# Forward cosine transform by unit in four column strips, with three turned buffers and a nine-slot ring

### What is the reference?

```python
v = jnp.moveaxis(x, -1, -3)                       # x is group_norm of the image
v = jnp.einsum('kn,bcxn->bcxk', D, v)             # cosine transform along each row
v = jnp.fft.rfft(v, axis=-2, norm='ortho')
vt = v[..., :32, :32]                             # 32 x 32 modes are kept
vt = jnp.einsum('ijab,ejab->eiab', R, vt)         # mixing matrices R (32,32,32,32), complex
spec = zeros.at[..., :32, :32].set(vt)
u = jnp.fft.irfft(spec, n=nX, axis=-2, norm='ortho')
u = jnp.einsum('kn,bcxk->bcxn', D, u)
return jax.nn.relu(moveaxis(u, -3, -1) + x @ W.T + b)
```

### What does the change do?

`columns` now treats one unit at a time. Each of the unit's four lines is a matmul of 128 columns to its own strip of 32 output partitions; the units of a PSUM bank stand side by side in its columns, where the lines did before. The constant `k_rowf` is reordered to match, and the copy to `rowspec` takes all partitions and, for the last bank, half the columns. The groups are gone, and with them the two turned buffers that phases 2 and 3 had in the memory of `conv_in`. Those two places are ring slots now, from the second pass of mixing on: slots were 5, 7, 7, 9 in the four passes and are 5, 9, 9, 9.

```diff
--- before.py
+++ after.py
@@ -55,12 +55,11 @@
 RING = 5
 POOL_MASKS = tuple(range(4, UNITS))
 MASK_LAG = 3
-R_ALIAS = 2
+R_ALIAS = 4
 SHIFT_RING = RING + 3
 MATRICES_AFTER = 8
 X1_AHEAD = 9
 TOUT = 3
-T_ALIAS = 2
 PHASES = 6
 
 
@@ -81,17 +80,17 @@
     dctj = dct.reshape(MODES, 2, HALF).transpose(2, 1, 0)
 
     rowf = np.zeros((4, 2, 4, QG, 2, 4, 4, 8))
-    for g in range(4):
+    for l4 in range(4):
         for s2 in range(2):
-            for l4 in range(4):
+            for g in range(4):
                 for sh in range(2):
                     line = 16 * (2 * sh + s2) + 4 * g + l4
                     if line < LINES:
                         for i in range(QG):
                             w = wave[:, :, QG * line + i].reshape(2, 4, 8)
-                            rowf[g, s2, l4, i, sh, :, 0] = -w[1]
-                            rowf[g, s2, l4, i, sh, :, 1] = w[0]
-                            rowf[g, s2, l4, i, sh, :, 2] = w[1]
+                            rowf[l4, s2, g, i, sh, :, 0] = -w[1]
+                            rowf[l4, s2, g, i, sh, :, 1] = w[0]
+                            rowf[l4, s2, g, i, sh, :, 2] = w[1]
 
 
     inv = wave * np.where(n == 0, 1.0, 2.0)[None, :, None]
@@ -141,7 +140,7 @@
 
         ring = [sb(f"ring{i}", [P, RSET]) for i in range(RING)]
         rbuf = [t[:, :] for t in ring] + [conv_in[:, 2 * RSET * i:2 * RSET * (i + 1)].bitcast(f32)
-                                         for i in range(R_ALIAS + T_ALIAS)]
+                                         for i in range(R_ALIAS)]
         rset = [t.rearrange("p (g w m) -> p g w m", g=4, w=2) for t in rbuf]
         stat = sb("stat", [P, 2, SETS, 4, 32])
         rowspec = sb("rowspec", [P, 4, BANK])
@@ -153,8 +152,6 @@
         moved = [t[:, 0:UN] for t in ring]
         moved += [masked[:, 0:UN]] + [ubuf[0][:, t, :, :].rearrange("p r c -> p (r c)")[:, 0:UN] for t in range(2)]
         tout = [sb(f"tout{i}", [HALF, 2, BANK]) for i in range(TOUT)]
-        for i in range(R_ALIAS, R_ALIAS + T_ALIAS):
-            tout.append(conv_in[0:HALF, 2 * RSET * i:2 * RSET * (i + 1)].bitcast(f32).rearrange("p (h m) -> p h m", h=2))
         junk = [sb(f"junk{i}", [P, UN], bf16) for i in range(2)]
         tables = {}
         packed = {}
@@ -269,7 +266,7 @@
         def r_slot(at):
 
 
-            return at % SETS % (RING, RING + R_ALIAS, RING + R_ALIAS, RING + R_ALIAS + T_ALIAS)[at // SETS]
+            return at % SETS % (RING if at < SETS else RING + R_ALIAS)
 
         def r_before(at):
 
@@ -404,10 +401,8 @@
                         pool.wait_ge(side_full, use_spec(before // SETS, MIX + before % SETS // 4) + 1)
                 elif at < SETS:
                     pool.wait_ge(shift_added, UNITS * NB)
-                elif at < 3 * SETS:
+                else:
                     pool.wait_ge(main_full, 2 * UNITS)
-                else:
-                    pool.wait_ge(cols_done, len(GROUPS))
                 nc.gpsimd.dma_start(rbuf[slot], ins["R"][k // 2, :, s]).then_inc(r_in[slot], 16)
 
             nc.gpsimd.memset(conv_in[:], 1.0)
@@ -534,18 +529,16 @@
                                                    con["k_ident"])
                     last.then_inc(a_full, 1)
 
-            group_ends = [units[-1] for units in GROUPS]
-
-            def columns(group):
-
-                units = GROUPS[group]
-                if units[0] % UNITS % 4 == 0 and group > 0:
-                    pe.wait_ge(rowspec_full, rowspec_no(units[0] - 1) + 1)
-                pe.wait_ge(a_copied, 2 * units[-1] + 2)
+            def columns(u):
+
+                g = u % UNITS % 4
+                if g == 0 and u > 0:
+                    pe.wait_ge(rowspec_full, rowspec_no(u - 1) + 1)
+                pe.wait_ge(a_copied, 2 * u + 2)
                 for h in range(2):
-                    for u in units:
-                        g = u % UNITS % 4
-                        last = nc.tensor.matmul(vps[32 * g:32 * g + 32, :], con["k_dctj"][:, h, :], tout[t_slot(u)][:, h, :],
+                    for l in range(UL):
+                        last = nc.tensor.matmul(vps[32 * l:32 * l + 32, P * g:P * (g + 1)], con["k_dctj"][:, h, :],
+                                                tout[u % TOUT][:, h, P * l:P * (l + 1)],
                                                 start=(h == 0), stop=(h == 1), skip_group_check=True)
                 last.then_inc(cols_done, 1)
 
@@ -625,8 +618,8 @@
                         turn(u - 1)
                     if mixing:
                         mix(k, sets + 1)
-                    if u - 2 in group_ends:
-                        columns(group_ends.index(u - 2))
+                    if 2 <= u <= 4 * UNITS + 1:
+                        columns(u - 2)
                     if mixing:
                         mix(k, sets + 2)
                         mix(k, sets + 3)
@@ -673,9 +666,9 @@
             def copy_turned(u):
                 for h in range(2):
                     act.wait_ge(a_full, 2 * u + h + 1)
-                    if h == 0 and t_before(u) is not None:
-                        act.wait_ge(cols_done, group_of(t_before(u)) + 1)
-                    nc.scalar.activation(tout[t_slot(u)][:, h, :], aps[h][0:HALF, :], ACT.Copy).then_inc(a_copied, 1)
+                    if h == 0 and u >= TOUT:
+                        act.wait_ge(cols_done, u - TOUT + 1)
+                    nc.scalar.activation(tout[u % TOUT][:, h, :], aps[h][0:HALF, :], ACT.Copy).then_inc(a_copied, 1)
 
             def square(u):
                 ph, n = divmod(u, UNITS)
@@ -685,12 +678,12 @@
                 take(image[ph % 2][:, UN * n:UN * (n + 1)], ACT.Square, {"bias": nk[ph][:]}, csq[ph][:, n:n + 1])
 
             def copy_columns(u):
-                act.wait_ge(cols_done, group_of(u) + 1)
+                act.wait_ge(cols_done, u + 1)
                 ph, s = divmod(rowspec_no(u), 4)
                 if s == 0 and ph > 0:
                     act.wait_ge(rows_turned, 2 * ph)
-                rows = P if s < 3 else 64
-                nc.scalar.activation(rowspec[0:rows, s, :], vps[0:rows, :], ACT.Copy).then_inc(rowspec_full, 1)
+                wide = BANK if s < 3 else BANK // 2
+                nc.scalar.activation(rowspec[:, s, 0:wide], vps[:, 0:wide], ACT.Copy).then_inc(rowspec_full, 1)
 
             root(0)
             lower(0)
@@ -1076,24 +1069,6 @@
 
 
 
-GROUPS = [(u, u + 1) for u in range(0, 2 * UNITS, 2)]
-GROUPS += [tuple(range(UNITS * ph + n, UNITS * ph + min(n + 4, UNITS))) for ph in (2, 3) for n in range(0, UNITS, 4)]
-
-
-def group_of(u):
-    return next(i for i, units in enumerate(GROUPS) if u in units)
-
-
-def t_slot(u):
-
-    return u % TOUT if u < 2 * UNITS else (u - 2 * UNITS) % (TOUT + T_ALIAS)
-
-
-def t_before(u):
-
-    return max((v for v in range(u) if t_slot(v) == t_slot(u)), default=None)
-
-
 def rowspec_no(u):
 
     return 4 * (u // UNITS) + u % UNITS // 4
```

### What did one profiled run look like?

One profiled execution on the slowest core, in us unless ns is written; L12 is line 12 of the kernel. 1 busy time (PEld: TensorE's weight loads), 2 busy tenths in 40 slices (PEclk: granted clock), 3 DMA queues, 4 the chain that ended last, 5 costly groups with the idle time before them and its releaser, 6 DMA issues.

```text
span 494.7 us, 8294 instructions; the slowest of 8 cores (482.7 to 494.7 us)
## 1 busy us (share of the span) xinstructions
PE 384.0 (78%) x2792; PEld 218.4 (44%) x2792; DVE 276.2 (56%) x537; ACT 167.0 (34%) x323; POOL 99.5 (20%) x136
## 2 busy tenths in 40 slices
PE   0010006949787998899999999999999978699996
PEld 0010003524443554556556566555665435465553
DVE  3847965469674883454565443566444458336433
ACT  0039743725444452244534243534344200000000
POOL 9005600658830002120002120001120001100000
PEclk9999997878999998899999999999999979879999
DMA  7996994395556129863004863003964522942444
GB/s 212 326 329 205 301 304 100 70 302 171 149 152 175 40 47 285 251 185 115 1 2 128 257 176 124 1 1 95 286 150 153 143 91 89 319 154 111 185 161 176
DMA packets 22680, 80.65 MB, mean 163 GB/s; under 512 B 3312, under 2 KB 3440, under 8 KB 22640
## 3 DMA queue, kind: packets, MB, share of 16 engines
q0 software_dynamic: 11456, 46.41, 32.5%
q1 hardware_dynamic: 11184, 33.72, 20.9%
HBM read 60.73 MB, written 12.85 MB: 149 GB/s over the span
## 4 chain that ended last, share of the span: by engine, by line
PE 52%; DMA 19%; issue 10%; DVE 7%; POOL 7%; SPq 2%; ACT 1%; DVEq 0%; POOLq 0%; ACTq 0%
PE main L509 16%; PE main L518 9%; DMA ring<-in_R 9%; PE aps L533 6%; DMA image<-in_x 5%; PE side L590 4%; PE vps L548 4%; DMA ring<-in_x,start 3%; PE side L569 3%; PE side L576 3%; PE main L484 3%; POOL ring L378 3%; PE main L495 2%; DMA conv_in<-conv_in 2%; SPq L333 2%
## 5 line engine op out<-in xcount | busy, mean ns | idle before, releaser
L509 PE MATMUL main<-image,wnorm 128*128 128x448 f32 x224 | 99.4, 567 | 0.0
L678 ACT ACTIVATE tout<-aps 112x512 f32<-112x512 f32 x92 | 49.9, 593 | 118.0 <-PE aps L533 114.4
L411 POOL DMA_DIRECT2D ring<-in_R x50 | 27.4, 553 | 211.5 <-PE side L590 209.1
L533 PE MATMUL aps<-slate,image 128*112 128x128 f32 x448 | 61.5, 282 | 10.0 <-DVE image L902 10.0
L533 PEld LDWEIGHTS aps<-slate,image 128*112 128x112 f32 x448 | 50.1, 137 | 21.0 <-issue 18.4
L644 ACT ACTIVATE junk<-image,nk 128x896 bf16<-128x896 f32 x56 | 58.2, 1040 | 0.0
L509 PEld LDWEIGHTS main<-image,wnorm 128*128 128x128 f32 x224 | 40.7, 195 | 33.9 <-issue 33.1
L911 DVE SCALAR_TENSOR_TENSOR image<-main,image 128x896 f32<-128x896 f32 x28 | 30.5, 1091 | 39.5 <-PE main L518 39.3
L905 DVE SCALAR_TENSOR_TENSOR image<-main,image 128x896 f32<-128x896 f32 x28 | 30.6, 1091 | 28.9 <-PE main L518 28.2
L548 PE MATMUL vps<-tout,slate 112*32 112x512 f32 x184 | 45.1, 634 | 0.0
L902 DVE SCALAR_TENSOR_TENSOR image<-main,cbias,image 128x896 f32<-128x896 f32 x28 | 32.1, 1146 | 17.3 <-PE main L495 16.1
(11 more groups left out here) (164 smaller groups left out, 466.2 us busy)
## 6 DMA issues: line engine op xcount, KB each, us to landing
ring<-in_R POOLq DMA_DIRECT2D x50, 512.0 KB, 8.3
image<-in_x SPq DMA_DIRECT2D x28, 448.0 KB, 12.8
out<-image SPq DMA_DIRECT2D x28, 448.0 KB, 2.8
conv_in<-in_R POOLq DMA_DIRECT2D x14, 512.0 KB, 9.0
conv_in<-conv_in SPq DMA_DIRECT2D x20, 114.0 KB, 4.5
conv_in<-conv_in SPq DMA_DIRECT2D x20, 113.9 KB, 4.0
shared<-shared SPq DMA_DIRECT2D x8, 114.0 KB, 2.6
shared<-shared SPq DMA_DIRECT2D x8, 113.9 KB, 2.6
```

Source lines behind the costliest of these rows:

```text
L509: nc.tensor.matmul(banks[:, h, 0:PAIR], wnorm[b][:], image[b][:, first:first + PAIR], start=True, stop=False, skip_group_check=True)
L533: last = nc.tensor.transpose(aps[h][0:HALF, P * l:P * (l + 1)], image[b][:, first:first + HALF], con["k_ident"])
L678: nc.scalar.activation(tout[t_slot(u)][:, h, :], aps[h][0:HALF, :], ACT.Copy).then_inc(a_copied, 1)
```

### How fast was the old version?

| | |
|---|---|
| time, median of 3 | 494.67 us (494.23 to 496.27) |
| profiled execution, slowest core (4) | the execution's own time is within the 494.23 to 496.27 us of the runs; span 494.7 us, clock 0.954 |
| spans of the cores | 482.7 to 494.7 us |
| busy: TensorE, VectorE, ScalarE, GpSimd | 384.0, 276.2, 167.0, 99.5 us |
| TensorE busy, 123 to 182 us (phase 0 and start of 1) | 51.6 of 59.0, clock 1.00 |
| 182 to 208 us (phase 1, mixing) | 21.6 of 26.0, clock 0.92, DMA share 0.83 |
| 208 to 245 us (rest of phase 1, start of 2) | 36.9 of 37.0, clock 0.97 |
| 245 to 320 us (phase 2) | 72.9 of 75.0, clock 1.00 |
| 320 to 396 us (phase 3) | 73.0 of 76.0, clock 1.00 |
| 396 to 440 us (phase 4) | 36.2 of 44.0, clock 0.81 |
| 440 to 494.7 us (rest of 4, and 5) | 50.6 of 54.7, clock 0.99 |
| matmuls of `columns` (L548), busy | 45.1 us from `tout`, 13.3 us from its aliases in `conv_in` (they overlap) |
| chain that ended last, largest by line | L509 16%, L518 9%, DMA of the mixing matrices 9%, turning (L533) 6%, mixing (L590) 4%, `columns` (L548) 4% |

### Faster or slower?

Change in run time: +1.5%.

| | before | after |
|---|---|---|
| time, median of 5 runs each | 494.99 us (494.23 to 496.45) | 503.86 us (502.83 to 509.66) |
| ratio after to before | | 1.0154, 95% interval 1.0121 to 1.0187 |
| profiled execution: span of its slowest core | 494.7 us | 501.3 us |
| mean span of the eight cores, profiled execution | 489.6 us | 497.0 us |
| mean granted clock of the eight cores | 0.971 | 0.953 |

The account below looks back on a forecast made before the run. TensorE was taken as the path from the second phase on: 10.9 us saved less 2.8 lost is 8.1; less 1.5 to 2 and about 1, plus about 1.7, net about 7, giving 487.8 us, between 484.0 and 492.8.

Parts of the forecast that it names:

- 16 pairs save 0.68 us each on TensorE: All phases with pairs: a pair of units falls from 1.84 to 1.16 us on TensorE, 10.9 us saved in sum.
- all but about 3 us of it reach the end: Losses to waits: 1.5 to 2 us in the first phase, about 1 us between mixing-matrix waits in the second.
- a busy share of 36.9 of 37 us from 208 us on: Second phase: TensorE busy for 36.9 of the 37 us from 208 to 245, so it is the path there.
- five pairs in the first phase: First phase: five pairs lie where TensorE waits 10.0 us in all for VectorE's addition; 1.5 to 2 us go there.
- a unit takes 0.58 us and four cost 2.32 us: New columns: 16 records per unit, priced like a mixing set at 0.58 us from start to start, four at 2.32 us.
- a group of four loses 0.47 us: Third and fourth phases: 6 groups of four, 1.85 us each before, lose 0.47 us each, 2.8 us in sum.
- the nine-slot ring gives 1.7 us back: Third and fourth phases: the nine-slot ring removes a wait of 0.9 us in each, about 1.7 us back.
- Three turned buffers did suffice: Turned buffers: three are enough, as a unit's columns run one slot before its buffer is copied into again.
- The prediction's own way to a slower time: 16 weight loads and semaphores per unit do not hide: 1.0 us a unit, 24 us added, about 511 us; slower 0.06.

### Why was the prediction wrong?

It forecast 487.8 us; 503.86 us were measured, slower instead of faster. The main cause has two sides. **The forecast saving did not reach the end, as most of it lay where other engines and transfers set the pace, and issuing one unit in every slot costs more than a group.** On one chip, where the kernel before took 494.31 us, the kernel with the four strips and the old groups took 496.36 us (ratio 1.002, interval 0.998 to 1.006), and the full change 503.82 us (ratio 1.019, interval 1.010 to 1.027): the step from groups to single units costs 7.5 us.

**That 16 pairs save 0.68 us each on TensorE, and all but about 3 us of it reach the end.** This step failed. It rests on TensorE being the path from the second phase on. 14 of the pairs hold units of the first two phases. With half of each pair's column matmuls left out there, 12.9 us of TensorE work, the kernel before ran at a ratio of 0.9991 (0.9961 to 1.0021): nothing of it reached the end. By the chain of waits on core 0, both before and after, the shift's gathers on GpSimd's queue, their masks and VectorE's additions set most of the pace of the first phase from 100 us on (5.3 us of TensorE's own work stand in the chain after, from 132.9 us, none before 153 us in the chain before); at its end the edge transfer of the second image (a DMA within `conv_in` that its convolution needs) lands at 153.0 us before and 152.5 us after; in the mixing of the second phase, two transfers into a five-slot ring do, on that core of 9.0 and 8.0 us before and 8.4 and 6.9 us after. The prediction read a busy share of 36.9 of 37 us from 208 us on, behind all of this, and gave it to the whole second phase, though the stretch ahead of it (182 to 208 us) had only 21.6 of 26.0 us; and it subtracted only the waits that were already there. A saving ahead of an event that comes at its own time makes the wait longer instead: in the run with half the columns, waits after 100 us grew from 31.9 to 39.6 us as a mean of the cores, 7.7 of the 12.9 us, and the time at the lower clock from 30 to 45 us, which took its part of the rest. (It also counted five pairs in the first phase; six are issued there.)

**That a unit takes 0.58 us and four cost 2.32 us, so that a group of four loses 0.47 us.** The 0.58 us was right as the distance between two starts, and wrong as a price. Between slots of the kernel a unit costs 0.77 us (5.11 against 4.34 us for a slot), because the turning ahead of it and the matmul behind it each lose about 0.1 us when the strips change. A group pays this once. Only the four units inside mixing slots, between matmuls of the same form, cost 0.44 us (272.29 to 272.73 us in the trace after). In each of the third and fourth phases that is 10 x 0.77 + 4 x 0.44 = 9.5 us, against 3 x 2.05 + 1.72 = 7.9 us for four groups: 3.2 us for both phases. Measured: 149.4 to 152.7 us, and 149.8 us with the strips in the old groups.

That sum counts each piece also where it is hidden, and it agrees with the measured 3.3 us partly by luck. The last group of each phase stood in the wait for the layer's means and cost nothing. From the first matmul of the columns to that of the means (L557, now L550) it is 2.05 us in both kernels; core 0, before and then after:

```profile
236.25 1.91 PE L548 MATMUL vps<-tout,slate 112*32 112x512 f32 x8
238.30 0.35 PE L557 MATMUL side<-mv,searly 128*128 128x1 f32 x2
```

```profile
239.28 0.64 PE L540 MATMUL vps<-tout,slate 112*32 112x128 f32 x16
241.33 0.35 PE L550 MATMUL side<-mv,searly 128*128 128x1 f32 x2 [1.41 <-DVEq L775]
```

In that pair's place one unit is hidden and the other costs 0.77 us in its own slot. Counted so, each phase loses 2 x 1.03 us (4 x 0.77 - 2.05) + 0.04 us (4 x 0.44 - 1.72) + 0.77 us = 2.9 us, 5.7 us for both. Against it, as a mean of the cores, waits of 2.8 us inside the two phases went (0.85 us for the mixing matrices, 1.95 us for the turned rows) and a wait of 0.7 us for an addition came: 3.6 us, of the 3.3 measured.

**That the nine-slot ring gives 1.7 us back.** The waits that it was to remove, 0.87 and 0.90 us on the slowest core (0.85 us in all as a mean of the cores), did go, but not through the ring: with the ring alone put back they stayed away (0.02 us), the two phases still took 152.7 us, and the whole 500.83 us (ratio 1.0136). Three turned buffers did suffice: ScalarE waited once for `columns` to free one before, 3.6 us on every core, and not at all after.

**What was not forecast: a group of columns was work done inside a wait.** The groups that end a phase ran while VectorE worked out the layer's means. Their end came just before the means, so the shorter unit ends earlier and waits: from 1.5 to 6.8 us over the four waits. With 1.15 us of matmuls whose result is not used put ahead of each of these waits, 4.6 us in all, the changed kernel took 499.89 us, against 500.83 us on the same chip for the changed kernel with its old ring: within the intervals (ratios 1.0065 to 1.0168 and 1.0092 to 1.0181) work at that place is free. A longer wait also came with a lower clock. The timeline of TensorE on core 0 behind the edge transfer, before and then after:

```profile
153.17 0.92 PE L495 MATMUL main<-conv_in,cedge 128*128 128x448 bf16 x4 [1.45 <-DMA conv_in<-conv_in]
153.93 1.04 PE L533 MATMUL aps<-slate,image 128*112 128x128 f32 x8
154.81 1.31 PE L484 MATMUL main<-conv_in,cfull 128*128 128x448 bf16 x6
```

```profile
152.65 1.65 PE L490 MATMUL main<-conv_in,cedge 128*128 128x448 bf16 x4 [4.68 <-DMA conv_in<-conv_in]
154.09 1.91 PE L528 MATMUL aps<-slate,image 128*112 128x128 f32 x8
155.93 1.08 PE L540 MATMUL vps<-tout,slate 112*32 112x128 f32 x16
156.95 1.93 PE L479 MATMUL main<-conv_in,cfull 128*128 128x448 bf16 x6
```

The wait grew from 1.45 to 4.68 us, and the turning behind it takes 1.91 us instead of 1.04: the clock is at its lower level of 1.2 GHz from 151.4 to 158.2 us, where it stayed at 2.4 GHz before. On that core the matmul on the means of the second phase starts at 162.69 instead of 159.93 us although the transfer landed 0.5 us sooner. The Trainium skill, page "TensorE: Matmul & The Clock Gate", section "HAM oscillation — how this bites in real kernels", describes this: a wait for a DMA between bursts of matmuls drops the clock, and the next burst runs at the lower rate. The trace agrees here: the wait is for a transfer, 4.68 us, and the clock fell to half there on all eight cores; with the wait filled by repeated matmuls no core fell there. At the start of the fifth phase the wait is for VectorE and shorter, 2.40 us, and the clock is low behind it too:

```profile
393.97 0.56 PE L550 MATMUL side<-mv,searly 128*128 128x1 f32 x2 [2.40 <-DVEq L775]
394.38 3.33 PE L504 MATMUL main<-image,wnorm 128*128 128x448 f32 x4
...
399.89 3.33 PE L504 MATMUL main<-image,wnorm 128*128 128x448 f32 x4
...
406.90 1.67 PE L504 MATMUL main<-image,wnorm 128*128 128x448 f32 x4
```

The main matmuls of a unit take 3.33 us here and 1.67 us two slots on.

How much of the loss the waits and the clock make is open. Taken as the mean span of the eight cores, the change costs 7.6 us (489.2 to 496.8 us on one chip). The kernel with half the columns and the one with strips in old groups have the lower clock too (0.956 and 0.954 against 0.969), and end only 0.8 and 1.8 us later by that measure, so the clock alone does not tell them from the full change. Between the strips in old groups and the full change lie 5.8 us, of which the profiles place 2.8 us in the third and fourth phases (149.8 to 152.6 us). The remainder is not located: the two profiled executions lie only 2.6 us apart by this measure (493.5 and 496.1 us). Filling the edge wait, or the four waits for the means, did not move the time beyond its interval. The prediction's own way to a slower time, weight loads that do not hide so that a unit costs 1.0 us instead of 0.58, had the direction but neither the size (0.77 us) nor the cause: four units in strips in a row cost 2.08 us where the old group took 2.05, so the extra is paid at each break between the forms and not at each weight load.

### What carries over to other kernels?

Price a small piece of work by whole slots with and without it, not by the distance between its start and the next: what it costs its neighbours is paid once a piece, so one large group can beat four pieces of the same total. Before counting a saving on a busy engine, look for the next event that comes at its own time (a transfer, another engine's chain), and expect what is saved ahead of it to come out as waiting. And a long operation next to a wait may be its filler: shortening or moving it can buy only a longer wait, and perhaps a lower clock behind it.

### What did the runs show of the hardware?

- Matmuls of 112x32 weights by 128 columns in four strips ran 16 records, one unit, in 0.44 us between others of that form; with 512 columns, 16 records took 1.72 us there for four units, 0.43 us each. The Trainium skill, page "TensorE: Matmul & The Clock Gate", section "Part 3: Packing small matmuls — row/col tiling", has small matmuls in separate tiles of the array run at the same time; the trace agrees: turning's 8 records of 128 columns at full width took 0.87 us to the next start, 0.11 us each, against 0.03 us a record in the strips.
- Going from full-width matmuls to column strips and back cost about 0.1 us on each side (from start to start, turning 0.92 to 1.01 us, the following matmul 0.87 to 0.96 us).
- Less TensorE work came with a lower granted clock: 0.969 to 0.956 with 12.9 us of work left out in the first two phases. A wait of 2.40 us for the means was followed by 10.2 us at the lower level (core 0 after, from 393.8 us).
